# A graph layer and a top-2 mixture of experts in one kernel: second LayerNorm and router logits in two groups per batch, a tanh softmax, one W1 copy, other distances between the steps

## The chip, the core and the metric

The kernel runs on one core of a Trainium2 chip. The metric is the time of one execution on the device in microseconds (us). The kernel before took 1587.04 us, the median of 3 runs (1585.16 to 1590.18).

## What is computed

Cut from the reference; x has 6250 rows of 256, there are 100,000 edges sorted by destination, all float32:

```python
h   = layernorm(x)
agg = segment_sum(h[src], dst) / max(degree, 1)
x   = x + concat([h, agg], axis=1) @ W.T + b
y0  = layernorm(x)                       # then a second one inside the experts' block
mu, var = mean(y0), mean((y0 - mu)**2)
xn  = (y0 - mu) * rsqrt(var + EPS) * gamma + beta
logits = xn @ Wr + br                    # 8 experts
top_vals, top_idx = top_k(logits, 2)
w   = softmax(top_vals)                  # of two values
for e in range(8):                       # exact gelu; W1 256x512, W2 512x256
    y_e = gelu(xn @ W1[e] + b1[e]) @ W2[e] + b2[e]
    y   = y + y_e * w_full[..., e]
x   = x + y
```

## The kernel before, in words

**Rows in slots, edges in steps.** The 6250 nodes stand in 49 slots of 128. The edges are worked in 830 steps (`STEPS`) of 128 edges. In a step POOL issues one gather of 128 rows of h (L522) into a ring of 17 buffers, PE multiplies a one-hot matrix with it (two matmuls, L592), and DVE adds the product to the slot's sum (L906). DVE writes the one-hot matrices (L796) twice per 17 steps. When a slot is complete, its mean, product with W, first sum and statistics follow over the next 9 steps.

**Batches.** Slots are routed in 13 batches (`SIZES`), large ones first and ones of 1 at the end. After a batch's last slot come the second LayerNorm (`sqrt` L452, `xn` L459), a transpose and two matmuls per slot for the logits (L634, L639), `route_choice`, the ranks on PE (L648 to L652), `route_places` and `tile_list`, each at a set number of steps after the one before. Then POOL scatters each slot's normalised rows twice (once per chosen expert) into a queue in DRAM (L529).

**Tiles.** 105 tiles (0 to 104) of 128 queued rows go through their expert, each with a step at which it begins (`begin_at`), 6 steps apart (`PACE`) while gathers run and 4 afterwards. Below, **T** is a tile's two transposes (L661), **H** the product with W1 (8 calls, L670), **Y** the one with W2 (L683). SP fetches a tile's rows 6 steps before it begins (`FETCH`, L398). ACT copies the expert's W1 into a buffer (L483), copies T's result (L487), applies Gelu (L493) and scales the output by the weight (L497). DVE reads a tile's token numbers and weights from the fetched rows (the **row** step, L961 to L963, which raises `row_up`) and adds b2 to Y's result (the **yb** step, L970). POOL adds the tile's output rows to `out` with an accumulating scatter (L540), `10 + AHEAD` steps after the tile began; each waits until the one before it has landed.

**What sets the order.** There is no scheduler: each engine runs a loop over the steps and issues, in every step, what the tables of numbers name for it, in the order of the code. So each engine works strictly in that order, and past the last gather (step 829) a step is only a place in it. Two such places matter below. SP's fetch of tile j waits for T and the row step of tile j-2, since there are two row buffers:

```python
                qt_up.wait(sp, j - 2)
                row_up.wait(sp, j - 2)
                row = sp.value_load(off_i[0:1, cell(j):cell(j) + 1], ...)
                sp.dma_start(qrow[h], queue[ds(row, P), :]).then_inc(s_row[h], 16)
```

And on DVE the row step of tile j stands 5 steps after its beginning, the yb step 7 steps after, so that past the last gather the order is yb of j-1, row of j, yb of j. Before the first tile of the last batch (tile 88) SP also writes 9 blocks of padding rows (L386, L387), two steps after the last batch's `tile_list`, and waits for them.

## Time and profile before

The profiled execution took 1585.06 us, and its span, first to last instruction, is 1583.4 us. By stretch (busy us of each engine; the clock is TensorE's mean granted clock, 1.00 being its upper level):

| us from the start | what runs | PE | DVE | ACT | POOL | clock |
|---|---|---|---|---|---|---|
| 0 to 58.2 | first LayerNorm, tables | 15.1 | 52.1 | 28.3 | 19.8 | 1.00 |
| 58.2 to 1419.5 | the 830 gathers, with tiles 0 to 77 | 1069.9 | 675.6 | 384.8 | 1056.2 | 0.87 |
| 1419.5 to 1494.3 | routing of the last batches, tiles to 87 | 53.2 | 25.7 | 40.2 | 22.0 | 0.84 |
| 1494.3 to 1583.4 | the last batch's tiles, 88 to 104 | 70.2 | 15.1 | 48.8 | 27.8 | 0.94 |

A tile is put into the stretch in which it goes through PE, the two around a boundary roughly. PE, DVE, ACT, POOL and SP are the five engines. An engine that is busy for most of a stretch need not bound it: what counts is which wait ends last there.

### The profile page before, as it was taken

Reading aid. Unit: us, or ns where it says so; the run is one execution under the profiler, and the core shown is the slowest. Engines: PE = TensorE matmul, PEld = TensorE weight load, DVE = VectorE, ACT = ScalarE, POOL = GpSimd, SP = SyncE. Lnnn points to the kernel's source line nnn. Section 1 sums busy time; section 2 is a strip of 40 time slices with the busy share of each in tenths; the row PEclk is TensorE's granted clock in tenths of the full one; section 3 lists DMA queues with packets and bytes.
Section 4 is the critical chain, followed back from the end, with each engine's and each line's share of the span. In section 5 each row is a group of like instructions: output and inputs, shape, how many; then the busy total and the mean of one; then the engine's idle time right before and its main releaser. Section 6 shows DMA issues by size and latency. Waiting matters only on the chain.

```text
span 1583.4 us, 22146 instructions
## 1 busy us (share of the span) xinstructions
PE 1208.5 (76%) x5524; PEld 894.9 (57%) x5524; DVE 768.6 (49%) x2569; ACT 502.1 (32%) x1086; POOL 1125.7 (71%) x1049
## 2 busy tenths in 40 slices
PE   2376886778689876978688869958879778778686
PEld 1143354555367654766466647726657567567575
DVE  9544356444545463546354634544634546463221
ACT  3300031212024421343034313503524334355464
POOL 3577777777777777777777777777777777772233
PEclk9987897887679986999699979978989889788899
DMA  8966553444345444544344444544544444442333
GB/s 265 314 196 185 155 180 119 123 115 119 115 124 130 117 117 121 129 120 109 110 134 115 123 115 121 125 106 124 127 117 117 129 118 114 122 124 41 77 55 50
DMA packets 127418, 202.56 MB, mean 128 GB/s; under 512 B 23484, under 2 KB 94964, under 8 KB 127168
## 3 DMA queue, kind: packets, MB, share of 16 engines
q0 software_dynamic: 60336, 136.52, 33.9%
q1 hardware_dynamic: 63428, 63.29, 13.0%
q10 hardware_dynamic: 3532, 1.34, 0.3%
q8 instruction: 49, 0.80, 0.2%
q14 instruction: 73, 0.60, 0.1%
HBM read 153.66 MB, written 48.21 MB: 127 GB/s over the span
## 4 chain that ended last, share of the span: by engine, by line
PE 37%; POOL 19%; DMA 15%; issue 12%; DVE 11%; ACT 5%; DVEq 1%; SPq 1%; ACTq 0%; POOLq 0%
PE psum L592 13%; POOL work L522 12%; DMA work<-h_rows,srcs 10%; PE psum L670 6%; PE psum L683 6%; PE psum L605 5%; POOL queue L529 4%; DMA out_dram<-expert_buf,tok_idx 3%; POOL out_dram L540 3%; DVE acc L906 3%; PE psum L639 1%; PE psum L606 1%; ACT pay L459 1%; PE psum L616 1%; ACT region L426 1%
## 5 line engine op out<-in xcount | busy, mean ns | idle before, releaser
L522 POOL DMA_INDIRECT work<-h_rows,srcs x830 | 834.1, 1005 | 265.0 <-issue 189.8
L592 PE MATMUL psum<-work 128*128 128x257 f32 x1660 | 575.7, 460 | 250.4 <-DMA work<-h_rows,srcs 180.9
L906 DVE TENSOR_TENSOR acc<-acc,psum 128x257 f32 x830 | 350.0, 422 | 610.8 <-PE psum L592 565.3
L592 PEld LDWEIGHTS psum<-work 128*128 128x128 f32 x1660 | 311.5, 217 | 431.0 <-DMA work<-h_rows,srcs 278.4
L540 POOL DMA_INDIRECT out_dram<-expert_buf,tok_idx x105 | 172.2, 1640 | 133.7 <-ACT expert_buf L497 67.9
L670 PE MATMUL psum<-expert_buf 128*128 128x128 f32 x1680 | 221.5, 288 | 11.7 <-issue 11.7
L670 PEld LDWEIGHTS psum<-expert_buf 128*128 128x128 f32 x1680 | 213.8, 203 | 22.0 <-issue 18.5
L683 PE MATMUL psum<-region,expert_buf 128*128 x840 | 217.4, 406 | 5.1 <-ACT expert_buf L493 3.6
L683 PEld LDWEIGHTS psum<-region,expert_buf 128*128 128x128 f32 x840 | 165.5, 207 | 29.9 <-issue 8.5
L796 DVE TENSOR_TENSOR work<-iota,rel 128x1152 f32<-128x1152 f32 x98 | 126.8, 1294 | 54.3 <-issue 30.0
L493 ACT ACTIVATE expert_buf<-psum,b_col 128x128 f32<-128x128 f32 x420 | 119.9, 368 | 93.8 <-PE psum L670 92.2
L437 ACT ACTIVATE acc<-acc,rdeg 128x256 f32<-128x256 f32 x49 | 25.0, 511 | 352.2 <-DVE rdeg L912 351.6
L529 POOL DMA_INDIRECT queue<-pay,place_i x98 | 99.6, 1017 | 30.8 <-issue 29.0
L497 ACT ACTIVATE expert_buf<-expert_buf,wcol 128x256 f32<-128x256 f32 x105 | 53.4, 508 | 207.2 <-DVE expert_buf L970 207.1
L483 ACT COPY expert_buf<-region 128x1024 f32 x105 | 110.5, 1052 | 4.3 <-issue 3.9
L605 PE MATMUL psum<-wgt,pair_t 128*128 128x256 f32 x392 | 108.8, 428 | 0.8 <-ACT pair_t L441 0.8
L605 PEld LDWEIGHTS psum<-wgt,pair_t 128*128 128x128 f32 x392 | 86.3, 221 | 16.9 <-ACT pair_t L441 1.4
L970 DVE TENSOR_TENSOR expert_buf<-psum,b_bc 128x256 f32<-128x256 f32 x105 | 44.2, 421 | 103.3 <-PE psum L683 95.9
L487 ACT COPY expert_buf<-psum 128x256 f32<-128x256 f32 x105 | 39.3, 375 | 172.4 <-PE psum L661 172.2
L661 PE MATMUL psum<-ident,expert_buf 128*128 128x128 f32 x210 | 44.6, 297 | 12.7 <-DMA expert_buf<-queue 11.2
L441 ACT COPY pair_t<-psum 128x512 f32<-128x512 f32 x49 | 28.7, 586 | 66.2 <-PE psum L600 66.1
L639 PEld LDWEIGHTS psum<-wr_sb,xn_t 128*128 128x128 f32 x196 | 30.5, 216 | 27.1 <-ACT xn_t L468 26.3
(196 smaller groups left out, 777.0 us busy)
## 6 DMA issues: line engine op xcount, KB each, us to landing
expert_buf<-queue SPq DMA_DIRECT2D x105, 130.0 KB, 2.4
work<-h_rows,srcs POOLq DMA_INDIRECT x830, 2.8
region<-in_L_ffn_W_dram SPq DMA_DIRECT2D x16, 512.0 KB, 6.2
h_rows<-region SPq DMA_DIRECT2D x7, 896.0 KB, 4.4
x_rows<-region SPq DMA_DIRECT2D x7, 896.0 KB, 11.9
own<-h_rows SPq DMA_DIRECT2D x49, 128.0 KB
own<-x_rows SPq DMA_DIRECT2D x49, 128.0 KB
out_dram<-acc SPq DMA_DIRECT2D x49, 128.0 KB, 2.7
```

The lines of the kernel that those rows point to most:

```text
L483: w1c_up.up(act.copy(w1_now[j % 2], w1_sb[:, ds(e, 1), :, :].rearrange("p a c h -> p (a c) h")))
L493: i = act.activation(gel[j % 2][:, k * P:(k + 1) * P], banks(j)[1][:, k * P:(k + 1) * P], ACT.Gelu, bias=b1_col[:, ds(e + k * X, 1)])
L497: ys_up.up(act.activation(ysb[j % YB], ysb[j % YB], ACT.Identity, scale=wcol[:, j % YB:j % YB + 1]))
L522: pool.indirect_dma_start(grow[:, t % RING, 0:D], None, h_rows, bass.IndirectOffsetOnAxis(srcs[:, t:t + 1], 0)).then_inc(got[t % RING], 16)
L529: pool.indirect_dma_start(queue, bass.IndirectOffsetOnAxis(place_i[:, b % 2, n % 2, n // 2:n // 2 + 1], 0), pay[:, b % 2, n // 2, :], None ...
L540: pool.indirect_dma_start(out, bass.IndirectOffsetOnAxis(tok_idx[:, j % YB:j % YB + 1], 0), ysb[j % YB], None, compute_op=ALU.add).then_in ...
L592: summed.up(pe.matmul(STEP_BANKS[t % BANKS][:, 0:GW], hot[:, k, :], grow[:, t % RING, :], start=True, stop=True))
L605: pe.matmul(PAIR[:, 0:D], pair_t[:, c * P:(c + 1) * P], wgt[:, c, :], start=(c == 0), stop=False)
L670: i = pe.matmul(banks(j)[1][:, units], w1_now[j % 2][:, c, units], xt[j % 2][:, c * P:(c + 1) * P], start=(c == 0), stop=(c == DC - 1))
L683: i = pe.matmul(banks(j)[2][:, 0:DO], gel[j % 2][:, k * P:(k + 1) * P], w2_sb[:, ds(e, 1), k, :].rearrange("p a o -> p (a o)"), start=(k = ...
L796: hot_up.up(dve.tensor_tensor(hot[:, k0:k0 + n, :], iota[:, :].unsqueeze(1).broadcast_to([P, n, P]), rel[:, first:first + n].unsqueeze(2). ...
L906: added.up(dve.tensor_tensor(sums, sums, STEP_BANKS[t % BANKS][:, 0:GW], ALU.add))
```

## The change

- `SIZES` is another table of 49 slots, `PACE` is 7, and past the last gather tiles stand 3 steps apart instead of 4.
- The second LayerNorm and the logits of a batch are done in two groups: all slots but the last 17 steps earlier, and the last slot at the old place. `route_choice` comes at a fixed 16 steps after the batch's last slot.
- The softmax of the two values is written with `tanh(d/2)`: three DVE operations go, and ACT uses Tanh for Exp.
- There is one W1 buffer instead of two; ACT fills it at the step at which the tile begins, not two before.
- On PE, H moves from 2 steps after the beginning to 3, and in the code ahead of T.
- There are seven output buffers instead of three, and the accumulating scatter stands 25 steps after the tile began instead of 20. Where that is past step 829, it stands 11 steps after. The scatters into the queue are set from `PLACES` by a similar rule.
- The padding rows, the fetch's distance and waits, and the row and yb steps of DVE keep their rules.

The core of the diff:

```diff
-    YB = 3
-    AHEAD = 10
+    YB = 7
+    AHEAD = 15
     FETCH = 6
-    PACE = 6
-    SIZES = [6, 6, 6, 6, 5, 5, 4, 3, 3, 2, 1, 1, 1]
+    PACE = 7
+    SIZES = [6, 6, 6, 5, 5, 5, 4, 3, 3, 2, 2, 1, 1]
...
+    GROUPS = [g for b, (lo, hi) in enumerate(BATCHES) for g in ((b, lo, hi - 1), (b, hi - 1, hi)) if g[1] < g[2]]
...
+    def logits_at(t):
+        return [r for _, lo, hi in GROUPS for r in range(lo, hi) if hi * STEPS // NT - 1 + 13 + 2 * (r - lo) == t]
...
-    CHOICE = [after(b, 15 + 2 * size(b)) for b in range(NB)]
+    CHOICE = [after(b, 16) for b in range(NB)]
...
-    SCATTER = [t + AHEAD for t in LISTS]
+    SCATTER = [t + AHEAD if t + AHEAD < STEPS else max(t + 3, STEPS) for t in PLACES]
...
-                t = max(t, begin_at[-1] + (PACE if begin_at[-1] + PACE < STEPS else 4))
+                t = max(t, begin_at[-1] + (PACE if begin_at[-1] + PACE < STEPS else 3))
             begin_at.append(t)
-    END = begin_at[-1] + 12 + AHEAD
+    SENT_AT = [t + 10 + AHEAD if t + 10 + AHEAD < STEPS else max(t + 11, STEPS) for t in begin_at]
+    END = SENT_AT[-1] + 2
...
-                ex_up.up(act.activation(ex[:, 0:n], dif[:, 0:n], ACT.Exp))
-            for j in begins(t + 2):
+                ex_up.up(act.activation(half[:, 0:n], dif[:, 0:n], ACT.Tanh, scale=0.5))
+            for j in begins(t):
...
-                hid_up.wait(act, j - 2)
+                hid_up.wait(act, j - 1)
                 e = expert[batch_of(j)][j - UPTO[batch_of(j)]]
-                w1c_up.up(act.copy(w1_now[j % 2], w1_sb[:, ds(e, 1), :, :].rearrange("p a c h -> p (a c) h")))
+                w1c_up.up(act.copy(w1_now, w1_sb[:, ds(e, 1), :, :].rearrange("p a c h -> p (a c) h")))
...
-            for j in begins(t - 10 - AHEAD):
+            for j in [i for i in range(ALL_TILES) if SENT_AT[i] == t]:
...
+            for j in begins(t - 3):
+                w1c_up.wait(pe, j)
...
             for j in begins(t):
                 pe.wait_ge(s_row[j % 2], 16 * (j // 2 + 1))
...
-            for j in begins(t - 2):
-                w1c_up.wait(pe, j)
...
-        d_own.then(dve.tensor_scalar(wa[:, 0:n], ex[:, 0:n], 1.0, None, ALU.add))
-        d_own.then(dve.reciprocal(wa[:, 0:n], wa[:, 0:n]))
-        d_own.then(dve.tensor_tensor(wb[:, 0:n], ex[:, 0:n], wa[:, 0:n], ALU.mult))
```

**PE, past the last gather.** An odd tile uses psum0 to psum2 and an even one psum5 to psum7, for T, H and Y in this order. Before, T and H are L661 and L670, Y is L683 (an ISA row loads the expert's address):

```order
L661 MATMUL psum0<-ident,expert_buf 128x128 x2
L670 MATMUL psum1<-expert_buf 128x128 x8
L683 ISA
L683 MATMUL psum7<-region,expert_buf 128x256
...
L661 MATMUL psum5<-ident,expert_buf 128x128 x2
L670 MATMUL psum6<-expert_buf 128x128 x8
```

In the change H is L667, T is L678 and Y is L690:

```order
L667 MATMUL psum1<-expert_buf 128x128 x8
L678 MATMUL psum5<-ident,expert_buf 128x128 x2
L690 ISA
L690 MATMUL psum7<-region,expert_buf 128x256
...
L667 MATMUL psum6<-expert_buf 128x128 x8
L678 MATMUL psum0<-ident,expert_buf 128x128 x2
```

Before, a tile's T and H stand together and the Y of the tile before follows. Now the order is H of tile j, T of j+1, Y of j-1: each T has moved ahead of a Y that it used to follow, and stands one H behind the Y before it.

**DVE, after the last batch's tile list** (which ends with the memset of zcol). Before, row steps are L961 to L963 and yb steps L970; psum2 is an odd tile's Y and psum7 an even one's:

```order
L877 MEMSET zcol 128x1
L961 CAST tok_idx<-expert_buf 128x1
L962 TENSOR_SCALAR wcol<-expert_buf,eq_ 128x1
L963 TENSOR_SCALAR wcol<-wcol,expert_buf 128x1
L970 ISA
L970 TENSOR_TENSOR expert_buf<-psum2,b2_bc 128x256
L961 CAST tok_idx<-expert_buf 128x1
L962 TENSOR_SCALAR wcol<-expert_buf,eq_ 128x1
L963 TENSOR_SCALAR wcol<-wcol,expert_buf 128x1
L323 TENSOR_LOAD ew_i
L970 ISA
L970 TENSOR_TENSOR expert_buf<-psum7,b2_bc 128x256
```

In the change the row step is L965 to L967 and the yb step L974:

```order
L881 MEMSET zcol 128x1
L965 CAST tok_idx<-expert_buf 128x1
L966 TENSOR_SCALAR wcol<-expert_buf,eq_ 128x1
L967 TENSOR_SCALAR wcol<-wcol,expert_buf 128x1
L974 ISA
L974 TENSOR_TENSOR expert_buf<-psum7,b2_bc 128x256
L965 CAST tok_idx<-expert_buf 128x1
L966 TENSOR_SCALAR wcol<-expert_buf,eq_ 128x1
L967 TENSOR_SCALAR wcol<-wcol,expert_buf 128x1
L974 ISA
L974 TENSOR_TENSOR expert_buf<-psum2,b2_bc 128x256
```

Before, the first row step behind the list is that of tile 85; now it is that of tile 84, and the row step of 85 stands behind the yb step of 84. SP fetches tiles 86 and 87 on those two row steps, and writes the padding rows after it has fetched 87.

**POOL, around the last gather.** Before, gathers are L522, scatters into the queue L529 and accumulating scatters L540:

```order
L540 DMA out_dram<-expert_buf,tok_idx 6400x256
L522 DMA work<-h_rows,srcs 128x256 x6
L540 DMA out_dram<-expert_buf,tok_idx 6400x256
L522 DMA work<-h_rows,srcs 128x256 x2
L529 DMA queue<-pay,place_i 51584x260 x2
L540 DMA out_dram<-expert_buf,tok_idx 6400x256 x3
L529 DMA queue<-pay,place_i 51584x260 x2
L540 DMA out_dram<-expert_buf,tok_idx 6400x256 x4
L529 DMA queue<-pay,place_i 51584x260 x2
L540 DMA out_dram<-expert_buf,tok_idx 6400x256 x21
```

In the change they are L529, L536 and L547:

```order
L547 DMA out_dram<-expert_buf,tok_idx 6400x256
L529 DMA work<-h_rows,srcs 128x256 x6
L536 DMA queue<-pay,place_i 51584x260
L547 DMA out_dram<-expert_buf,tok_idx 6400x256 x3
L536 DMA queue<-pay,place_i 51584x260 x5
L547 DMA out_dram<-expert_buf,tok_idx 6400x256 x3
L536 DMA queue<-pay,place_i 51584x260
L547 DMA out_dram<-expert_buf,tok_idx 6400x256
L536 DMA queue<-pay,place_i 51584x260
L547 DMA out_dram<-expert_buf,tok_idx 6400x256 x22
```

Ahead of the last gather stood 92 scatters and 77 accumulating scatters; now 90 and 76 stand there, and 8 and 29 behind it.

## Rows read from the trace of the kernel before

**Rows 1.** Groups on POOL: count | busy us, mean ns | idle before, releasers:

```profile
L522 POOL DMA_INDIRECT work<-h_rows,srcs x830 | 834.1, 1005 | 265.0 <-issue 189.8 <-PE psum L592 60.0 <-DMA h_rows<-region 12.4
L540 POOL DMA_INDIRECT out_dram<-expert_buf,tok_idx x105 | 172.2, 1640 | 133.7 <-ACT expert_buf L497 67.9 <-DMA out_dram<-expert_buf,tok_idx 38.9 <-issue 26.9
L529 POOL DMA_INDIRECT queue<-pay,place_i x98 | 99.6, 1017 | 30.8 <-issue 29.0 <-DVE place_i L843 1.2 <-DMA out_dram<-expert_buf,tok_idx 0.6
```

**Rows 2.** Timeline of POOL: start, duration, what, idle before and its releaser:

```profile
58.19 1.91 POOL L522 DMA_INDIRECT work<-h_rows,srcs  x1 [12.36 <-DMA h_rows<-region]
...
252.50 1.00 POOL L529 DMA_INDIRECT queue<-pay,place_i  x1 [1.23 <-DVE place_i L843]
...
1418.49 0.95 POOL L522 DMA_INDIRECT work<-h_rows,srcs  x1 [0.30 <-issue]
```

**Rows 3.** Timeline of PE in the even part of the end:

```profile
1509.26 0.38 PE L661 MATMUL psum<-ident,expert_buf 128*128 128x128 f32 x2
...
1512.01 1.89 PE L683 MATMUL psum<-region,expert_buf 128*128 x8
1513.74 0.38 PE L661 MATMUL psum<-ident,expert_buf 128*128 128x128 f32 x2
```

**Rows 4.** Timeline of DVE there, one yb step and the end of a row step:

```profile
1514.05 0.42 DVE L970 TENSOR_TENSOR expert_buf<-psum,b_bc 128x256 f32<-128x256 f32 x1 [3.56 <-PE psum L683]
...
1514.75 0.21 DVE L963 TENSOR_SCALAR wcol<-wcol,expert_buf 128x1 f32<-128x1 f32 x1
```

**Rows 5.** SP's next fetch; SP's longest wait, 1441 to 1580; fetches' median time to landing:

```profile
1515.76 0.34 SPq L398 DMA_DIRECT2D expert_buf<-queue  x1
...
SPq L28 <- DVE wcol L963: 88.7, 21, 10.0
...
expert_buf<-queue SPq DMA_DIRECT2D x15, 130.0 KB, 2.0
```

**Rows 6.** Timeline of PE where a Y directly follows a T:

```profile
1471.36 0.43 PE L661 MATMUL psum<-ident,expert_buf 128*128 128x128 f32 x2
1471.62 1.94 PE L683 MATMUL psum<-region,expert_buf 128*128 x8
```

**Rows 7.** Timeline of DVE, the end of the last batch's list:

```profile
1476.05 0.06 DVE L877 MEMSET zcol<- 128x1 f32 x1
```

**Rows 8.** Timeline of SP's queue: fetch of tile 87, padding rows, fetches from tile 88:

```profile
1477.83 0.35 SPq L398 DMA_DIRECT2D expert_buf<-queue  x1
1479.01 8.10 SPq L386 DMA_DIRECT2D queue<-padrow  x8
...
1491.73 4.33 SPq L398 DMA_DIRECT2D expert_buf<-queue  x3
```

**Rows 9.** Timeline of PE: a Y after a wait; T of tiles 87, 88, 90, 104:

```profile
1423.57 3.62 PE L683 MATMUL psum<-region,expert_buf 128*128 x8
...
1479.95 0.69 PE L661 MATMUL psum<-ident,expert_buf 128*128 128x128 f32 x2 [4.61 <-DMA expert_buf<-queue]
...
1494.29 0.69 PE L661 MATMUL psum<-ident,expert_buf 128*128 128x128 f32 x2 [5.15 <-DMA expert_buf<-queue]
...
1504.78 0.38 PE L661 MATMUL psum<-ident,expert_buf 128*128 128x128 f32 x2
...
1567.76 0.38 PE L661 MATMUL psum<-ident,expert_buf 128*128 128x128 f32 x2
```

**Rows 10.** Timeline of POOL at the end, accumulating scatters of tiles 89 and 104:

```profile
1511.51 1.55 POOL L540 DMA_INDIRECT out_dram<-expert_buf,tok_idx  x1 [3.02 <-DMA out_dram<-expert_buf,tok_idx]
...
1579.72 1.56 POOL L540 DMA_INDIRECT out_dram<-expert_buf,tok_idx  x1 [3.40 <-issue]
```

**Rows 11.** Stretch, length, busy us of PE, PEld, DVE, ACT, POOL, PE clock, DMA share, GB/s:

```profile
60.00:180.00 120.00, 77.68 (x234) 47.26 (x234) 53.52 (x120) 4.89 (x9) 92.26 (x92) 0.82 0.68 218
180.00:1419.00 1239.00, 992.25 (x4520) 732.00 (x4519) 620.54 (x2044) 379.38 (x811) 961.68 (x908) 0.87 0.46 122
```

**Rows 12.** Group of ACT's table loads ahead of Exp:

```profile
L474 ACT ACT_TABLE_LOAD x13 | 16.7, 1283 | 0.2
```

More of the change, by code:

```diff
@@ L155, in build @@
     served = sb("served", [P, X + 1])
-    small = sb("small", [P, 8, BM])
-    u1, sd2, rr, nm, dif, ex, wa, wb = (small[:, n, :] for n in range(8))
+    small = sb("small", [P, 6, BM])
+    u1, sd2, rr, nm, dif, half = (small[:, n, :] for n in range(6))
     lg, top = sb("lg", [P, BM, X]), sb("top", [P, BM, X])
@@ L233, in build @@
         xt[h], o = at(eflat, o, D)
-        w1_now[h], o = at(eflat, o, DC, H)
         gel[h], o = at(eflat, o, H)
+    w1_now, o = at(eflat, o, DC, H)
     for h in range(YB):
@@ L281, in ends, with slot_batch @@
         return [r for r in range(NT) if (r + 1) * STEPS // NT - 1 == t]
+    def slot_batch(r):
+        return next(b for b in range(NB) if r < BATCHES[b][1])
+    GROUPS = [g for b, (lo, hi) in enumerate(BATCHES) for g in ((b, lo, hi - 1), (b, hi - 1, hi)) if g[1] < g[2]]
     def closes(t):
-        return [b for b, (_, hi) in enumerate(BATCHES) if hi * STEPS // NT - 1 == t]
+        return [g for g, (_, _, hi) in enumerate(GROUPS) if hi * STEPS // NT - 1 == t]
+    def logits_at(t):
+        return [r for _, lo, hi in GROUPS for r in range(lo, hi) if hi * STEPS // NT - 1 + 13 + 2 * (r - lo) == t]
     def size(b):
@@ L480, in scalar_stream @@
                     expert[batch_of(j)] = experts(act, "a", batch_of(j))
-                hid_up.wait(act, j - 2)
+                hid_up.wait(act, j - 1)
                 e = expert[batch_of(j)][j - UPTO[batch_of(j)]]
-                w1c_up.up(act.copy(w1_now[j % 2], w1_sb[:, ds(e, 1), :, :].rearrange("p a c h -> p (a c) h")))
-            for j in begins(t):
+                w1c_up.up(act.copy(w1_now, w1_sb[:, ds(e, 1), :, :].rearrange("p a c h -> p (a c) h")))
                 qt_up.wait(act, j)
-                hid_up.wait(act, j - 2)
                 xt_up.up(act.copy(xt[j % 2], banks(j)[0][:, 0:D]))
@@ L652, in tensor_stream @@
                 rank_up.up(pe.matmul(ROUTE[:, 384:384 + n * X].rearrange("p (a b) -> p a b", a=n), ones_b[:, :], both[:, 0:n, :], start=True, stop=True))
+            for j in begins(t - 3):
+                w1c_up.wait(pe, j)
+                xt_up.wait(pe, j)
+                gel_up.wait(pe, before(j))
+                for k in range(HC):
+                    units = slice(k * P, (k + 1) * P)
+                    for c in range(DC):
+                        i = pe.matmul(banks(j)[1][:, units], w1_now[:, c, units], xt[j % 2][:, c * P:(c + 1) * P],
+                                      start=(c == 0), stop=(c == DC - 1))
+                hid_up.up(i)
             for j in begins(t):
@@ L662, in tensor_stream @@
                 qt_up.up(i)
-            for j in begins(t - 2):
-                w1c_up.wait(pe, j)
-                xt_up.wait(pe, j)
-                gel_up.wait(pe, before(j))
-                for k in range(HC):
-                    units = slice(k * P, (k + 1) * P)
-                    for c in range(DC):
-                        i = pe.matmul(banks(j)[1][:, units], w1_now[j % 2][:, c, units], xt[j % 2][:, c * P:(c + 1) * P],
-                                      start=(c == 0), stop=(c == DC - 1))
-                hid_up.up(i)
             for j in begins(t - 6):
```

103 lines of the change are left out of this document (51 added, 52 removed).

## The prediction

> **What bounds the kernel now.** I read the groups of instructions on POOL first, then POOL's timeline from its first gather to its last, and then the end, engine by engine.
>
> Until the last gather it is POOL's issue. The 830 gathers take 1005 ns each and nearly all have 0.30 us of idle ahead of them [rows 1]. From the first at 58.19 to the end of the last at 1419.44 [rows 2] the only longer gap on POOL is 1.23 us ahead of a scatter, once; so PE, DVE and ACT set nothing in these 1361 us as long as POOL isn't held up. The mean lies above the 0.95 us of the last gather [rows 2]: 830 x 0.055 = 46 us is in gathers that were held longer, as the 1.91 us of the first.
>
> Behind the last gather, 164 us are left, and here the waits are chains between engines. To the end of the last batch's list, 1476.11 [rows 7], it is routing mixed with tiles, 56.7 us. From there to T of tile 88, 1494.29 [rows 9], it is 18.2 us, of which the padding rows take most: SP begins them at 1479.01 and can fetch tile 88 at 1491.73, 12.72 us later [rows 8]. Then come 17 tiles. T of tile 91 starts at 1509.26 and T of 92 at 1513.74 [rows 3]: 4.48 us a tile. POOL's accumulating scatters, each waiting for the landing of the one before, run from 1511.51 to 1579.72 in 15 intervals of 4.55 us [rows 10]. So two chains of equal length stand side by side there, PE with its fetches and the scatters.
>
> The fetch is close to being a third. Y of tile 90 ends at 1513.90 [rows 3]; the yb step starts at 1514.05 and the row step of tile 91 behind it ends at 1514.96 [rows 4]; SP issues the fetch of tile 93 at 1515.76, 0.80 us later, and such a fetch lands 2.0 us after its 0.34 us of issue [rows 5], at 1518.10. In 1441 to 1580 SP waited 21 times for that row step, 88.7 us in all [rows 5]. From the end of a Y to the next possible T on fetched rows this is 0.15 + 0.91 + 0.80 + 2.34 = 4.20 us. Before, a T, an H and a Y stand between the two on PE, the 4.48 us of one tile, and the chain just fits.
>
> **The change part by part.**
>
> *Before the last gather.* Two scatters and one accumulating scatter are moved behind it: 2 x (1.017 + 0.30) + 1.640 + 0.30 = 4.6 us that POOL no longer issues first [rows 1]. The two groups, the tanh and the distance of 7 act on engines that POOL covers; if the cover fails, POOL waits, which happens when PE is 17 steps behind. The logits of the first group now fall just behind the one-time products for b1, where PE is late, and I allow 0 to 4 us. The 46 us of held gathers depend on what runs beside them; I allow 6 us either way. Taken: -4.6.
>
> *Last gather to the end of the last list.* H, Y and T that stand in between are as many as before, give or take one. The built program has a table load ahead of Tanh in the first two batches only, so Exp's load and the reload for Gelu behind it fall away, 2 x 1.28 us [rows 12], though the first may be partly covered. `route_choice` no longer queues behind a yb step, but the list now queues behind one more. Taken: -2, bounds -10 and +6.
>
> The Trainium skill ("ScalarE: Activation LUTs", section "Table sets: the hidden batching unit") lists tanh in the sets of exp and of sigmoid and not in that of gelu. By that, Tanh would cost the loads that Exp cost, and this term would be 0. No run shows yet which is so. The page says that a switch costs 2.66 us, the drain with it; the row has 1.28 for the load.
>
> *List to T of tile 88.* Now the first row step behind the list is tile 84's. So from the list's end come: the row step, some 0.6 of the 0.91 that it and the yb step took, SP and landing 0.80 + 2.34, T of 86 and Y of 84, yb and row of 85 (0.15 + 0.91), SP 0.80, and 1.18 from the fetch of 87 to the padding rows (1477.83 to 1479.01), then 12.72 and 2.34. T and Y take 2.20 us where one follows the other at the upper clock [rows 6]. Behind a wait of several us a Y took 3.62 instead of 1.89 and a T 0.69 instead of 0.38 [rows 3, 9], so 4.2 at the lower one, and PE has waited here for the list: I take 4.2. Sum 26.0 us against 18.2: +7.8 (+5.8 at the upper clock).
>
> *T of 88 to T of 90.* T and Y at the lower clock 4.2, then 4.20 to the next T: 8.4 us, against 10.5, from 1494.29 to 1504.78 [rows 9]: -2.1.
>
> *T of 90 to T of 104.* This is the term that decides. On PE, T of j+2 stands right ahead of Y of j, and between Y of j-1 and that T there is one H (2 us). The fetch for T of j+2 waits for the row step of j, that queues on DVE behind the yb step of j-1, and that waits for Y of j-1. So Y, yb, row, fetch, T, Y is now a closed chain with one turn per tile: 2.20 + 4.20 = 6.40 us. The H hides in it; the scatters' 4.55 does too, and the seven output buffers have nothing to hold back. 14 turns are 89.6 us; before, 1504.78 to 1567.76 was 63.0 [rows 9]: +26.6. If the landing is as short as T of 87 had it, 1477.83 to 1479.95, a turn is 6.2.
>
> The Trainium skill ("DMA: Bandwidth & Descriptors", section "Rules for kernel authors") says to issue a DMA early and wait late, so that its fixed cost is covered; that rule speaks against this edit, which takes the cover away. Its section "Anatomy of one DMA" gives about 2.0 us as the fixed cost on POOL's path; with 2.0 for the 2.34 here a turn would be 6.06, and the time some 5 us less. The rows decide.
>
> *The clock in these turns.* PE works 4.2 of 6.4 us, two thirds. From 60 to 180, where it was busy for 77.7 of 120, the granted clock was 0.82; from 180 to 1419, with 992 of 1239, 0.87 [rows 11]. With levels of 0.5 and 1, 0.82 and 0.87 mean the lower level for 36% and 26% of the time. A turn at the lower level costs 2.0 us more in T and Y. Taken 30%: 14 x 0.30 x 2.0 = +8.4; bounds 0 and +28.
>
> *Behind T of 104.* One Y more stands there, mostly beside a scatter: +1.
>
> *Sum*: -4.6 - 2 + 7.8 - 2.1 + 26.6 + 8.4 + 1 = +35.1 us. On the profiled execution's own 1585.06 that is 1620.2. Its time is 2.0 below the median of the three runs, so against that median: 1622.
>
> **The rivals.**
>
> *The scatters as the only chain (faster).* If fetches kept up, seven buffers and the later scatters would let POOL run its 29 accumulating scatters one behind the other from the last gather on: 29 x 4.55 = 132, plus 3.7 behind the last, ends near 1415 + 1 + 136 = 1552, 31 us faster, 1556 by the median. It decides if T of 88 comes early enough that its output is ready after 12 scatters, 55 us past the last gather. The list alone ended at 56.7 and the padding rows come behind it, which speaks against it.
>
> *The turns are hidden (no change).* If the fetch of j+2 were issued ahead of the yb step it queues behind, the end would keep 4.5 us a tile: 35.1 - 26.6 - 8.4 leaves 0, 1587. The order of DVE in the change speaks against it, and SP's 88.7 us of waits for that row step.
>
> *The lower clock throughout (slower still).* Every turn at the lower level, 8.4 us: +28 instead of +8.4, 1642. For it speaks that one wait of about 5 us was enough at tile 88 [rows 9]; against it, that at the lower level PE has hardly any idle time left in a turn.
>
> **How the numbers follow.** About 0.3% is what a measurement of this kernel can tell from no change, 5 us. The forecast has a chance of 0.78, the lower clock throughout 0.09, hidden turns 0.06, the scatters alone 0.07. The first two are slower by over 0.3% (0.87), the third within it (I put 0.06), the fourth faster (0.07). For the range: below, no loss by the clock and turns of 6.2 give 1622 - 8.4 - 2.8, and 9 more for the stretch to the list and POOL's phase, 1602; above, a clock twice as costly and 8 for the rest, 1638. Inside are about 8 in 10; the two rivals below 1602 hold 0.13 and the high clock cost a little.
>
> **What would show it.** In the profile after: the last gather ends near 1415, with POOL's gaps still 0.30; no table load between `route_choice` and the weights in the last batches; T of 88 near 1495; from there T to T 6.4 us or a little more, each T with a wait for the fetch of about 2 us ahead of it, SP waiting for the row step every time, and POOL's scatters waiting for ACT and not for the one before. I am wrong if T to T is 4.5, or if T of 88 comes 20 us earlier.

## The result and the profile after

The changed kernel takes 1616.02 us (median of 9 runs) against 1585.64 for the kernel before (10 runs): a ratio of 1.0185, 95% interval 1.0164 to 1.0206, 30 us slower. A second comparison gave 1.0178 (1.0141 to 1.0215). So 1622 was 6 us too high, and the sign and the range held.

Two executions of the changed kernel were profiled, with spans of 1606.5 and 1620.4 us; their mean, 1613.5, stands 30.1 above the span of the trace before. The program is the same in both, so the difference between them is a measure of chance, and the table below gives both. In line numbers after, row step L965 to L967, yb L974, H L667, T L678, Y L690, W1 copy L492, data copy L494, Gelu L500, Tanh L483, fetch L408, padding rows L396 and L397, gather L529, accumulating scatter L547.

The turn of the end, in the first trace. Timeline of PE (start, duration, what, idle before and its releaser), for [rows 3, 9]:

```profile
1529.06 0.44 PE L678 MATMUL psum<-ident,expert_buf 128*128 128x128 f32 x2 [2.10 <-DMA expert_buf<-queue]
1529.33 1.94 PE L690 MATMUL psum<-region,expert_buf 128*128 x8
...
1535.18 0.69 PE L678 MATMUL psum<-ident,expert_buf 128*128 128x128 f32 x2 [2.12 <-DMA expert_buf<-queue]
1535.66 3.36 PE L690 MATMUL psum<-region,expert_buf 128*128 x8
```

What stands between that Y and the next T, on DVE (yb, then the end of the row step) and on SP (the fetch), for [rows 4, 5]:

```profile
1531.41 0.42 DVE L974 TENSOR_TENSOR expert_buf<-psum,b_bc 128x256 f32<-128x256 f32 x1 [5.18 <-PE psum L690]
...
1532.12 0.21 DVE L967 TENSOR_SCALAR wcol<-wcol,expert_buf 128x1 f32<-128x1 f32 x1
...
1533.13 0.34 SPq L408 DMA_DIRECT2D expert_buf<-queue  x1
```

Y ends at 1531.27, yb starts 0.14 later, the row step ends at 1532.33, SP issues the fetch 0.80 later, and T starts 2.05 behind that issue: 3.91 us, link by link the chain of the prediction, with PE idle for 2.12 us ahead of T. The waits of the end say the same: SP's own (1441 to 1606), then those of POOL and PE (1414 to 1606), as releaser, us in total, times, longest:

```profile
SPq L28 <- DVE wcol L967: 116.5, 19, 11.2
...
POOL out_dram L547 <- ACT expert_buf L504: 105.5, 19, 10.5
...
PE psum L678 <- DMA expert_buf<-queue: 50.0, 19, 6.5
```

The accumulating scatters, which before went one behind the other's landing [rows 10], now wait for ACT's scaled output (L504), which stands behind yb and so behind that tile's Y.

Behind the list: SP's fetch of tile 87, the padding rows' first issue, the fetches from tile 88, and on PE T of tiles 86 and 88 with the Y behind the first, for [rows 8, 9]:

```profile
1472.81 0.35 SPq L408 DMA_DIRECT2D expert_buf<-queue  x1
1473.99 0.35 SPq L396 DMA_DIRECT2D queue<-padrow  x1
...
1485.01 1.55 SPq L408 DMA_DIRECT2D expert_buf<-queue  x2
...
1466.60 0.69 PE L678 MATMUL psum<-ident,expert_buf 128*128 128x128 f32 x2 [5.47 <-DMA expert_buf<-queue]
1467.09 3.51 PE L690 MATMUL psum<-region,expert_buf 128*128 x8
...
1487.18 0.69 PE L678 MATMUL psum<-ident,expert_buf 128*128 128x128 f32 x2 [6.51 <-DMA expert_buf<-queue]
```

The last gather and the end of the last list in the first trace, and the same two in the second, for [rows 2, 7]:

```profile
1412.17 0.95 POOL L529 DMA_INDIRECT work<-h_rows,srcs  x1 [0.30 <-issue]
...
1462.97 0.06 DVE L881 MEMSET zcol<- 128x1 f32 x1
```

```profile
1423.49 0.95 POOL L529 DMA_INDIRECT work<-h_rows,srcs  x1 [0.30 <-issue]
...
1476.03 0.06 DVE L881 MEMSET zcol<- 128x1 f32 x1
```

The prediction's sum, term by term (us against the trace before):

| term | predicted | first trace | second trace |
|---|---|---|---|
| end of the last gather | -4.6 | -6.3 | +5.0 |
| from there to the end of the last list | -2 | -6.8 | -5.0 |
| list to T of 88 | +7.8 | +6.0 | +6.1 |
| T of 88 to T of 90 | -2.1 | -1.4 | -1.3 |
| T of 90 to T of 104, clock included | +35.0 | +30.8 | +31.5 |
| behind T of 104 | +1 | +0.8 | +0.6 |
| sum | +35.1 | +23.1 | +37.0 |

Against the trace before, the whole cost is in the 14 turns; the other terms together are -7.7 and +5.5, near zero in the mean, and the one that differs between the two traces lies in POOL's gathers.

### The profile page after: what moved, and what is told of

It reads as the page before. It is cut to its first block, busy times and chain, and to the rows that moved or that the text cites. A ratio compares the mean times of both kernels' runs of the same rounds, so it can differ in the third digit from the quotient of the medians.

```text
span 1606.5 us, 22069 instructions
## 1 busy us (share of the span) xinstructions
PE 1210.1 (75%) x5524; PEld 898.1 (56%) x5524; DVE 767.5 (48%) x2574; ACT 501.9 (31%) x1094; POOL 1124.4 (70%) x1049
## 4 chain that ended last, share of the span: by engine, by line
PE 35%; POOL 21%; DMA 15%; issue 12%; DVE 9%; ACT 5%; SPq 1%; DVEq 1%; ACTq 0%; POOLq 0%
POOL work L529 14%; PE psum L599 12%; DMA work<-h_rows,srcs 11%; PE psum L690 8%; PE psum L667 6%; POOL queue L536 4%; PE psum L612 3%; POOL out_dram L547 3%; DMA expert_buf<-queue 2%; DVE acc L910 2%; PE psum L646 1%; PE psum L613 1%; ACT expert_buf L500 1%; PE psum L678 1%; DMA out_dram<-expert_buf,tok_idx 1%
## 5 line engine op out<-in xcount | busy, mean ns | idle before, releaser
L529 POOL DMA_INDIRECT work<-h_rows,srcs x830 | 833.4, 1004 | 265.2 <-issue 189.5
L547 POOL DMA_INDIRECT out_dram<-expert_buf,tok_idx x105 | 171.6, 1634 | 152.1 <-ACT expert_buf L504 106.7
L690 PE MATMUL psum<-region,expert_buf 128*128 x840 | 231.1, 425 | 11.2 <-ACT expert_buf L500 8.2
L667 PE MATMUL psum<-expert_buf 128*128 128x128 f32 x1680 | 220.8, 288 | 2.6 <-ACT expert_buf L492 2.4
L667 PEld LDWEIGHTS psum<-expert_buf 128*128 128x128 f32 x1680 | 216.3, 204 | 10.6 <-ACT expert_buf L492 3.2
L690 PEld LDWEIGHTS psum<-region,expert_buf 128*128 128x128 f32 x840 | 174.6, 215 | 49.5 <-issue 22.6
L500 ACT ACTIVATE expert_buf<-psum,b_col 128x128 f32<-128x128 f32 x420 | 120.2, 370 | 168.3 <-PE psum L667 168.0
L536 POOL DMA_INDIRECT queue<-pay,place_i x98 | 99.7, 1017 | 36.4 <-issue 29.3
L492 ACT COPY expert_buf<-region 128x1024 f32 x105 | 110.3, 1051 | 31.4 <-PE psum L667 27.7
L974 DVE TENSOR_TENSOR expert_buf<-psum,b_bc 128x256 f32<-128x256 f32 x105 | 44.2, 421 | 146.0 <-PE psum L690 133.4
L494 ACT COPY expert_buf<-psum 128x256 f32<-128x256 f32 x105 | 39.0, 371 | 237.8 <-PE psum L678 236.9
L612 PE MATMUL psum<-wgt,pair_t 128*128 128x256 f32 x392 | 102.5, 409 | 2.7 <-ACT pair_t L451 2.5
L612 PEld LDWEIGHTS psum<-wgt,pair_t 128*128 128x128 f32 x392 | 80.4, 206 | 18.1 <-ACT pair_t L451 5.1
L504 ACT ACTIVATE expert_buf<-expert_buf,wcol 128x256 f32<-128x256 f32 x105 | 53.5, 509 | 95.4 <-DVE expert_buf L974 95.2
L678 PE MATMUL psum<-ident,expert_buf 128*128 128x128 f32 x210 | 44.8, 297 | 50.5 <-DMA expert_buf<-queue 50.5
L678 PEld LDWEIGHTS psum<-ident,expert_buf 128*128 128x128 f32 x210 | 28.9, 152 | 63.1 <-DMA expert_buf<-queue 54.9
```

Of the source, the lines that this page charges most:

```text
L492: w1c_up.up(act.copy(w1_now, w1_sb[:, ds(e, 1), :, :].rearrange("p a c h -> p (a c) h")))
L500: i = act.activation(gel[j % 2][:, k * P:(k + 1) * P], banks(j)[1][:, k * P:(k + 1) * P], ACT.Gelu, bias=b1_col[:, ds(e + k * X, 1)])
L529: pool.indirect_dma_start(grow[:, t % RING, 0:D], None, h_rows, bass.IndirectOffsetOnAxis(srcs[:, t:t + 1], 0)).then_inc(got[t % RING], 16)
L536: pool.indirect_dma_start(queue, bass.IndirectOffsetOnAxis(place_i[:, b % 2, n % 2, n // 2:n // 2 + 1], 0), pay[:, b % 2, n // 2, :], None ...
L547: pool.indirect_dma_start(out, bass.IndirectOffsetOnAxis(tok_idx[:, j % YB:j % YB + 1], 0), ysb[j % YB], None, compute_op=ALU.add).then_in ...
L612: pe.matmul(PAIR[:, 0:D], pair_t[:, c * P:(c + 1) * P], wgt[:, c, :], start=(c == 0), stop=False)
```

## The experiments

The theory: the turn is the closed chain Y, yb, row, fetch, T, Y, closed because the row step of a tile stands behind the yb step of the tile before it on DVE, and T ahead of Y on PE. The rivals: the single W1 copy, PE's clock, or the scatters set the turn. Ratios are to the kernel before on the same chip.

**Four steps between the tail's tiles again.**

```
-                t = max(t, begin_at[-1] + (PACE if begin_at[-1] + PACE < STEPS else 3))
+                t = max(t, begin_at[-1] + (PACE if begin_at[-1] + PACE < STEPS else 4))
```

> The changed kernel with tiles 4 steps apart past the last gather instead of 3; nothing else. Theory (closed chain Y, yb, row, fetch, T, Y with one turn per tile): with 4 steps PE's order becomes T of j, Y of j-1, H of j, T of j+1, so a fetch has two Ys to land behind, the turn falls from 6.7 us (T of 90 at 1496.3 to T of 104 at 1590.1) to 4.5 to 4.6, set by PE or by the accumulating scatters, and about 14 x 2.1 = 30 us come back. The order of SP changes with it: the padding rows stand ahead of the fetch of tile 87, so T of 88 may come some 8 us sooner, near 1479. Time 1570 to 1585. Rival (the one W1 copy and its wait for the H before it make the turn long): the turn stays over 6 us and the time at 1608 to 1618.

Measured: 1579.98 us, ratio 0.995 (0.9932 to 0.9969). All of the loss is gone with one number, but not all of it in the turns: 14 of them take 72.8 us instead of 93.8, and the last list ends 40.2 us past the last gather instead of 49.9 and 51.7, some 10 us that I had not expected. T of 88 stands at 1482.1, not 1479. The turn is 5.20, not the 4.5 of the kernel before, so something else comes next.

**The row step two steps earlier on DVE.**

```
-            for j in begins(t - 5):      # vector_stream, the row step
+            for j in begins(t - 3):
```

> The changed kernel with DVE's row step 3 steps after the tile's beginning instead of 5; nothing else, so PE, ACT and the distance of 3 stay. Theory (closed chain): the row step of tile j now stands ahead of the yb step of j-1, the fetch of j+2 is issued one tile earlier, the waits of T for a fetch go, and a turn is 4.1 to 4.6 us, by PE's work or by the scatters' chain of 4.55. T of 88 a few us sooner too, since SP need not wait for yb of 84 ahead of the padding rows. Time 1568 to 1585. Rival (W1 copy, or the clock, makes the turn long): the turn stays over 6 us, time 1608 to 1618.

Measured: 1573.31 us, ratio 0.9909 (0.9879 to 0.9939), with the tiles still three steps apart. The row step now stands ahead of that yb step. Timeline of PE, T to T, then of POOL's accumulating scatters in the same stretch, then the windows view of it (stretch, length, busy us of PE, PEld, DVE, ACT, POOL, PE clock, DMA share, GB/s):

```profile
1510.95 0.38 PE L678 MATMUL psum<-ident,expert_buf 128*128 128x128 f32 x2
...
1514.68 0.38 PE L678 MATMUL psum<-ident,expert_buf 128*128 128x128 f32 x2
...
1515.28 1.55 POOL L547 DMA_INDIRECT out_dram<-expert_buf,tok_idx  x1 [3.00 <-DMA out_dram<-expert_buf,tok_idx]
1519.86 1.56 POOL L547 DMA_INDIRECT out_dram<-expert_buf,tok_idx  x1 [3.02 <-DMA out_dram<-expert_buf,tok_idx]
...
1496.00:1548.00 52.00, 51.86 (x360) 48.98 (x361) 12.34 (x56) 40.09 (x98) 16.48 (x11) 1.00 0.39 62
```

PE goes from T to T in 3.73 us without a gap and at the upper clock, and with a single W1 buffer. So neither the copy nor PE's own work set the 6.7. The end is now the scatters' alone: 16 intervals between tiles 88 and 104 are 75.2 us, 4.70 each.

**T behind Y on PE.** The block of T stands behind that of Y in the step, so that Y no longer waits for a T on fetched rows; DVE's order stays.

```
-            for j in begins(t):          # PE, T: the whole block, from here ...
...
             for j in begins(t - 6):      # PE, Y
...
+            for j in begins(t):          # ... to here
```

> The changed kernel with T put behind Y in PE's code; DVE, ACT, SP and the distance of 3 stay. Theory (closed chain): the order on PE is H, Y, T, the fetch of j+2 has a T, an H and a Y to hide behind as before the change, one turn of the chain is spread over two tiles (4.2 + T 0.4 + 0.5 for the copy + H 1.9 + Y 1.9 = 8.9), so 4.5 us a tile; time 1570 to 1587. Rival (the row step's place alone, or W1, sets the turn): it stays over 6 us, time 1608 to 1618.

Measured: 1578.37 us, ratio 0.9951 (0.993 to 0.9971), a turn of 4.73. The chain can be opened at either of its two orders, PE's or DVE's.

**The kernel before with three steps.** One number in the other direction, with two W1 buffers, three output buffers and Exp:

```
-                t = max(t, begin_at[-1] + (PACE if begin_at[-1] + PACE < STEPS else 4))
+                t = max(t, begin_at[-1] + (PACE if begin_at[-1] + PACE < STEPS else 3))
```

> The kernel before with one digit changed: tiles 3 steps apart past the last gather instead of 4. Theory (closed chain): 3 steps alone put Y of j-2 behind T of j on PE, with two W1 buffers, three output buffers and the softmax by Exp; the turn becomes 6.2 to 6.8 us, 14 turns cost 24 to 32 us more, and the time is 1608 to 1620. Rival (the turn needs the one W1 copy, or H ahead of T): the turn stays at 4.5 and the time at 1580 to 1592.

Measured: 1626.07 us, ratio 1.0249 (1.0219 to 1.028). A turn on PE with its Y at the lower clock, T to T 7.82; the one behind it took 6.19, as short as in the changed kernel:

```profile
1543.58 0.69 PE L661 MATMUL psum<-ident,expert_buf 128*128 128x128 f32 x2 [2.15 <-DMA expert_buf<-queue]
1544.05 3.33 PE L683 MATMUL psum<-region,expert_buf 128*128 x8
...
1551.40 0.44 PE L661 MATMUL psum<-ident,expert_buf 128*128 128x128 f32 x2 [2.23 <-DMA expert_buf<-queue]
```

The mean turn is 6.69, that of the changed kernel 6.70. The three steps alone close the chain; none of the other parts of the change is needed for it. The time is 6 us above the range that was expected, and not by the turns: 14 take 93.7 us, 30.7 more than before. From the last gather to the end of the last list it is 67.6 us, against 56.7 in the kernel before. So the distance of three costs some 11 us there too, as in the changed kernel with four steps against three.

**A longer link.** Three additions more between yb and row:

```
             for j in begins(t - 5):
+                if j >= ALL_TILES - 17:
+                    for _ in range(3):
+                        d_own.then(dve.tensor_tensor(pair_t[:, 0:D], pair_t[:, 0:D], pair_t[:, D:2 * D], ALU.add))
```

> The changed kernel with three extra additions of 128x256 on the vector engine ahead of the row step of each of the last 17 tiles, results into a scratch that nothing reads any more, each waiting for the one before. A 128x256 addition of this engine took 0.42 us in the trace, so the link between the bias step and the row step grows by about 1.3 us. Theory (closed chain Y, yb, row, fetch, T, Y sets the turn): each of the 14 turns between T of tile 90 and T of tile 104 goes from 6.70 to about 8.0 us, and the kernel gets 19 to 22 us slower than the changed kernel, near 1636, a ratio near 1.032. Rival (TensorE's own 4.1 us of work at the upper clock and the lower clock behind its gaps, or the scatters at 4.7 us, set the turn): the vector engine is idle for more than half of each turn, so nothing moves, 1616.

Measured: 1658.34 us, ratio 1.0438 (1.0398 to 1.0478): 42 us over the changed kernel, twice the 19 to 22. The mean turn is 9.65, 2.95 more. DVE's additions; a T with the Y behind it on PE, the end of the row step, SP's fetch and the next T; then the windows of the 14 turns here (first) and in the changed kernel (second, from its own trace):

```profile
1527.55 1.35 DVE L963 TENSOR_TENSOR pair_t<-pair_t 128x256 f32<-128x256 f32 x3
...
1522.96 0.69 PE L678 MATMUL psum<-ident,expert_buf 128*128 128x128 f32 x2 [3.31 <-DMA expert_buf<-queue]
1523.44 3.62 PE L690 MATMUL psum<-region,expert_buf 128*128 x8
...
1529.31 0.21 DVE L970 TENSOR_SCALAR wcol<-wcol,expert_buf 128x1 f32<-128x1 f32 x1
...
1530.33 0.34 SPq L408 DMA_DIRECT2D expert_buf<-queue  x1
...
1533.01 0.69 PE L678 MATMUL psum<-ident,expert_buf 128*128 128x128 f32 x2 [3.25 <-DMA expert_buf<-queue]
...
1504.00:1639.00 135.00, 82.88 (x364) 71.36 (x364) 30.48 (x98) 42.45 (x99) 22.78 (x15) 0.76 0.18 29
```

```profile
1500.00:1590.00 90.00, 59.01 (x343) 51.73 (x342) 11.55 (x52) 39.67 (x92) 21.78 (x14) 0.92 0.25 41
```

The additions took the 1.35 us that were expected of them. Of the other 1.6, 1.1 are T and Y: from the start of T to the end of Y it is 3.78 us in the mean of the 14 turns, against 2.70 in the changed kernel, since Y is at the lower clock in nearly all of these turns, and there in 4 of 14. The last 0.5 stand between the row step's end and T, 3.41 us against 2.94, that is, in SP's fetch and its landing; why these rows came later was not taken apart. The chain is confirmed; its price was taken at the clock of the shorter gap, and with the longer gap PE was granted the lower clock far more often.

**What sets 5.20 at four steps.** My first answer was the one W1 buffer: H, Gelu, W1 copy, data copy, H. I moved the Gelu out of that:

```
-            for j in begins(t - 3):      # scalar stream, Gelu; with four steps
+            for j in begins(t - 4):
```

> The changed kernel with the tail's tiles four steps apart (the earlier run: a turn of 5.20 us, 1580) and, on top, ACT's Gelu step of a tile one step later, so that ACT makes the next tile's W1 copy and data copy ahead of this tile's Gelu. Theory (with one W1 copy a second chain, H of a tile, its Gelu 1.14, the next W1 copy 1.04, the data copy, the next H, sets 5.20): taking the Gelu out of that chain leaves about 4.1 us, and the next bound is the chain of accumulating scatters at 4.70 us, as with the early row step; 14 turns at 0.5 us less are 7 us, near 1573. Rival (the 5.20 is set by TensorE, the fetches or the scatters): no change, 1580, or slower, since Y waits for a later Gelu.

Measured: 1616.54 us, ratio 1.0169 (1.0131 to 1.0208), some 36 us slower than with four steps alone: 23 in the 14 turns (96.0 for 72.8), 14 between the last gather and T of tile 90 (86.0 for 72.4). The expectation fell. Timeline of ACT (W1 copy, Gelu), then of PE, here:

```profile
1526.83 1.04 ACT L492 COPY expert_buf<-region 128x1024 f32 x1 [5.28 <-PE psum L667]
...
1528.04 1.14 ACT L500 ACTIVATE expert_buf<-psum,b_col 128x128 f32<-128x128 f32 x4
...
1524.75 1.95 PE L667 MATMUL psum<-expert_buf 128*128 128x128 f32 x16
...
1529.34 1.99 PE L690 MATMUL psum<-region,expert_buf 128*128 x8 [2.42 <-ACT expert_buf L500]
```

H ends at 1526.70, both copies and then the Gelu follow, and Y at 1529.34 waits for the Gelu, and the next H for Y: 6.41 a turn at the upper clock, 6.86 in the mean. At four steps PE's list has Y of a tile ahead of H of the next, which I had missed; the copies had simply been put into that chain. With four steps alone the same reading gives H, Gelu, Y, H. Timeline of PE and ACT there:

```profile
1522.07 1.95 PE L667 MATMUL psum<-expert_buf 128*128 128x128 f32 x16
...
1525.45 1.99 PE L690 MATMUL psum<-region,expert_buf 128*128 x8 [1.21 <-ACT expert_buf L500]
1527.27 1.95 PE L667 MATMUL psum<-expert_buf 128*128 128x128 f32 x16
...
1524.15 1.14 ACT L500 ACTIVATE expert_buf<-psum,b_col 128x128 f32<-128x128 f32 x4 [2.44 <-PE psum L667]
...
1526.10 0.40 ACT L494 COPY expert_buf<-psum 128x256 f32<-128x256 f32 x1
```

The data copy is done at 1526.50 and H starts at 1527.27, right behind Y: the copies have 0.77 us to spare. Two runs on that reading. Half of each W1 copied in the last 17 tiles:

```
-                w1c_up.up(act.copy(w1_now, w1_sb[:, ds(e, 1), :, :].rearrange("p a c h -> p (a c) h")))
+                part = 1 if j >= ALL_TILES - 17 else DC
+                w1c_up.up(act.copy(w1_now[:, 0:part, :], w1_sb[:, ds(e, 1), 0:part, :].rearrange("p a c h -> p (a c) h")))
```

> Four steps between the tail's tiles (turn 5.20 us), and ACT copies only half of each W1 for the last 17 tiles (the other half stays that of an earlier tile, so their values are left wrong). It tells apart two readings of the 5.20. First reading (H, its Gelu, the one W1 buffer's copy 1.04, the data copy, the next H): the copy falls by 0.5 us and the turn with it, to 4.7, and 14 turns give 7 us, near 1573. Second reading (with four steps PE's list has Y of a tile ahead of H of the next, so H 1.95, Gelu 1.14, Y 1.99 and the next H follow one another, 5.20 with two hand-overs of 0.15; the data copy is done 0.77 us before that H starts): the turn stays 5.20, near 1580.

And H one step earlier, ahead of that Y:

```
-            for j in begins(t - 3):      # PE, H; with four steps
+            for j in begins(t - 2):
```

> Four steps between the tail's tiles, and PE's H step one step earlier, so that H of a tile stands ahead of Y of the tile before it. Second reading (H, Gelu, Y, H in PE's order set 5.20): that chain is open, and what is left are H 1.95, Gelu 1.14, W1 copy 1.04, data copy 0.36 and some 0.3 of hand-overs, 4.8 us, or the scatters' 4.70: a turn of 4.7 to 4.9, 4 to 7 us faster than with four steps alone, near 1575. First reading (the W1 copy's chain set 5.20): the turn stays 5.20, near 1580.

Measured: with half the copy 1581.53 us and a turn of 5.20, unchanged; with the early H a turn of 4.70. The second reading holds. Timeline of PE with the early H:

```profile
1521.14 2.02 PE L667 MATMUL psum<-expert_buf 128*128 128x128 f32 x16 [0.63 <-ACT expert_buf L492]
1523.00 1.89 PE L690 MATMUL psum<-region,expert_buf 128*128 x8
...
1525.74 2.02 PE L667 MATMUL psum<-expert_buf 128*128 128x128 f32 x16 [0.63 <-ACT expert_buf L492]
```

Here H does wait for the W1 copy, 0.63 us. The time didn't follow, though: 1583.15 us, ratio 0.9975 (0.9954 to 0.9996), no gain where 4 to 7 us were expected. In its trace the turns give 7 us (65.8 for 14, against 72.8), and the stretch from the last gather to T of tile 88 takes 9 more (71.0 against 61.9). The early H changes PE's list in that stretch too; what there waits for it was not taken apart and stays open.

**Exp in place of Tanh, twice.** The softmax as before, everything else as changed; the second time beside the changed kernel itself.

```
-                ex_up.up(act.activation(half[:, 0:n], dif[:, 0:n], ACT.Tanh, scale=0.5))
+                ex_up.up(act.activation(ex[:, 0:n], dif[:, 0:n], ACT.Exp))
...
+        d_own.then(dve.tensor_scalar(wa[:, 0:n], ex[:, 0:n], 1.0, None, ALU.add))
+        d_own.then(dve.reciprocal(wa[:, 0:n], wa[:, 0:n]))
+        d_own.then(dve.tensor_tensor(wb[:, 0:n], ex[:, 0:n], wa[:, 0:n], ALU.mult))
```

> The changed kernel with the softmax of two by Exp, add, reciprocal, multiply and subtract as before, and everything else as changed. It prices the Tanh alone. Theory: per batch an Exp table load comes back (1.28 us) and a Gelu table load behind it, and three small vector instructions of about 0.2 us; only those behind the last gather count, 1 to 3 us, near 1618, so that most of the 13 us that the changed kernel gained ahead of the last list come from its groups, steps and scatters. Rival (the Tanh gave most of that gain): 6 to 13 us slower than the changed kernel, 1622 to 1629.

> The kernel with the softmax by Exp again, beside the changed kernel on the same chip. In the first trace of it the stretch from the last gather's end to the end of the last list took 57.8 us against 49.9 with Tanh, with four table loads of 1.28 us around the two last batches' Exp (5.1 us) and six small vector instructions more (1.2 us); the comparison of times could not tell 1 us from 7. Theory (the loads lie on the path of the last two batches, and only there): 5 to 8 us slower than the changed kernel, a ratio to it near 1.004, and the stretch takes 56 to 59 us again. Rival (the loads are hidden and the stretch was long by chance): equal times within 2 us, and the stretch near 50.

> The changed kernel as it stands, once more, as the partner of the next run on the same chip, and for a second trace of it. Expected: a ratio of 1.0185 as before. It also tells how far the first trace's times are its own: the last gather ended there at 1413.1, and in four traces of kernels that share this stretch with it at 1414.5, 1419.7, 1420.3 and 1422.4; theory: that end scatters by some 9 us from execution to execution with the count of POOL transfers that took over 1.2 us instead of 0.95 (54 to 62 of 830 there), so that the 6.3 us that the first trace shows ahead of the last gather are mostly chance; here it should stand at 1413 plus about 0.9 us for each such transfer beyond 54. Rival: the change moved it by 6 us, and it stands within 1 us of 1413.

Measured: 1619.66 us, ratio 1.0194 (1.0164 to 1.0224), then 1619.08, 1.02 (1.0178 to 1.0222), beside 1616.21, 1.0178, for the changed kernel. By the ratios Exp is 1.4 and 3.5 us slower, each with 6 to 7 us of uncertainty, so the times can't tell 0 from 8 us and don't bear out the 5 to 8 us that were expected. The traces say more. From the last gather's end to the end of the last list it is 57.8 and 59.4 us with Exp, and 49.9, 51.7 and 50.2 in the three traces with Tanh and the same order (changed, again, longer link). Timeline of ACT with Exp, table loads in that stretch:

```profile
1422.67 1.28 ACT L483 ACT_TABLE_LOAD   x1
1426.25 1.28 ACT L500 ACT_TABLE_LOAD   x1
...
1457.00 1.28 ACT L483 ACT_TABLE_LOAD   x1
1459.84 1.28 ACT L500 ACT_TABLE_LOAD   x1
```

None of these four stands in the trace of the changed kernel. They are 5.1 us of the 8, and the six small instructions that DVE does more for the two batches are about 1.2. A switch costs little more than its load: the copy ahead of the second load ends at 1426.22 and Gelu starts at 1427.54, 1.32 us. So Tanh is worth some 8 us in this stretch; that the whole kernel gains as much was not shown.

The gathers' end in the second trace came even later than expected, 1424.4 against 1420. The groups of gathers in the two traces of the changed kernel, first and second, for [rows 1]:

```profile
L529 POOL DMA_INDIRECT work<-h_rows,srcs x830 | 833.4, 1004 | 265.2 <-issue 189.5 <-PE psum L599 61.9 <-DMA h_rows<-region 12.4
```

```profile
L529 POOL DMA_INDIRECT work<-h_rows,srcs x830 | 844.2, 1017 | 265.5 <-issue 186.8 <-PE psum L599 63.7 <-DMA h_rows<-region 12.8
```

10.8 us more busy time in the same 830 instructions, and equal idle time: with a first gather 0.5 us later (58.67 for 58.19) that is the 11.3 us between the two ends. In all twelve traces of kernels with the changed kernel's list on POOL up to there (all but the two with the code before) the end lies between 1412.8 and 1424.4, mean 1418.8; in the two with the code before, 1419.4 and 1420.9.

**The best version.** The early row step, and the addresses of the padding rows copied right behind the last update of the counters and not behind the list, with SP issuing the nine rows ahead of the fetch of tile 87:

```
-            if t == LISTS[NB - 1] + 2:
-                list_up.wait(sp, NB - 1)
+            if t == PLACES[NB - 1]:
+                pslot_up.wait(sp)
...
         d_own.then(dve.tensor_tensor(carry[:, :], carry[:, :], total[:, :], ALU.add))
+        if b == NB - 1:
+            pslot_up.up(dve.tensor_copy(pslot_i[:, :], carry[0:1, :]))
```

> The early row step (earlier run: 1573.3) and, on top, the nine padding rows are written earlier: their eight addresses are copied right behind the last update of the counters, not behind the tile list, and SyncE issues them ahead of the fetch of tile 87. Theory (the 24 us between the end of the list and T of tile 88 hold the 8.1 us of SyncE's nine issues and the landing of the last one, one behind the other): the padding rows start near 1465 instead of 1472.3, the fetch of tile 88 goes out near 1477.5 instead of 1484.8, T of tile 88 stands near 1479.6 instead of 1486.9, and the accumulating scatters, which then run 4.7 us apart from there, end some 7 us sooner: near 1566. Rival (the accumulating scatters of tiles 82 to 87 or the fetch of tile 87, now 2 us later, take the gain): 1571 to 1574.

Measured: 1566.62 us, ratio 0.9876 (0.984 to 0.9912), the fastest of all, 1.2% below the kernel before. Timeline of SP, then of PE at T of tiles 87 and 88:

```profile
1453.56 8.23 SPq L396 DMA_DIRECT2D queue<-padrow  x8
...
1463.10 15.39 SPq L408 DMA_DIRECT2D expert_buf<-queue  x5
...
1465.37 0.69 PE L678 MATMUL psum<-ident,expert_buf 128*128 128x128 f32 x2 [6.93 <-DMA expert_buf<-queue]
...
1473.02 0.38 PE L678 MATMUL psum<-ident,expert_buf 128*128 128x128 f32 x2
```

T of 87 pays for the padding rows now, and T of 88 waits for nothing. Of the 15.6 us between the spans with the early row step alone (1579.6) and this one (1564.0), 9.6 are an earlier last gather, on a list of POOL that is the same up to there, so I take them for chance; from the last gather on it is 151.2 against 157.2, 6.0 us, as the medians say (6.7) and as expected.

## Why the prediction was right

*The turns* were the step that decided, and it held: the chain, its links and what opens it. Its length at the upper clock was put at 6.40 and is 6.2, the lower of the two values given, since the fetch landed sooner (T 2.05 behind the issue, not 2.34). The 6.06 worked out beside it, with 2.0 for the landing, was not reached: the shortest of the 28 turns of both traces is 6.12.

*The clock in these turns.* A share of 30% was taken from windows far away, and 4 of 14 turns fell to the lower level. That 4 of 14 is so near 30% is luck as far as these runs show: the windows hold other work, and between the changed kernel and the longer link the granted clock fell from 0.92 to 0.76 with PE busy for nearly the same share of the turns (66% and 61%). The cost of one was put at 2.0 and is 1.6: Y 3.36 for 1.94 and T 0.69 for 0.44 with their overlap. So four are 6.4 us, and all that stands over 14 turns of 6.2 is 7.0 and 7.7 us, not 8.4. Together the two are the 4 us by which +35.0 was too much.

*The lower clock throughout*, a rival, did not come true, but the longer link shows how near it was: with 3.1 to 4.2 us of idle time ahead of T, not 2.1 to 2.6, nearly every turn is at that level.

*List to T of 88.* Of 26.0 us, 24.1 came. PE was indeed at the lower clock at T of 86 and Y behind it (1466.60 to 1470.60, 4.0 against 4.2). What was too long is the padding rows: from their first issue to the fetch of tile 88 it was 11.02 (1473.99 to 1485.01), not the 12.72 of before.

*Last gather to the end of the last list.* -2 against -5.0 and -6.8: inside the bounds, but the term was mis-sized, in two ways that work against each other. I counted the two table loads of the last batch; those of the batch before stand in the same stretch, behind the last gather too, and tiles' Gelu wait behind them. And I put nothing for the distance of three in this stretch, which costs some 11 us there: with four steps it is 40.2 us in the changed kernel and 56.7 in the kernel before, with three 49.9 and 51.7, and 67.6. So the other parts of the change are worth some 16 us here, and the distance takes more than half of that back. The step on the Trainium skill ("ScalarE: Activation LUTs", section "Table sets: the hidden batching unit") is answered by the runs: Tanh needs no load beside Gelu here. In the whole trace of the changed kernel there are 2 loads ahead of 13 Tanh, as the built program had it:

```profile
L483 ACT ACT_TABLE_LOAD x2 | 2.6, 1283 | 0.0
```

With Exp there are 13, and 33 ahead of Gelu instead of 22. The term 0 that the prediction worked out from that page of the Trainium skill would have been the worse one. The two groups have a price in loads that the prediction did not name: 21 ahead of Sqrt instead of 12, so that all loads together fall from 49 to 46 only.

*Before the last gather.* By the ends alone -4.6 can't be confirmed: they lie 11 us apart in two traces of the same program, so the first trace's -6.3 is no confirmation. But the groups of gathers (in [rows 1] and above) split the stretch. From the start of the first gather to the end of the last, less the busy time of the gathers themselves, it is 527.2 us before (1419.44 - 58.19 - 834.1) and 521.5 and 521.6 in the two traces: 5.6 us less in both, the three instructions and the wait of 1.23 us that is no longer there. In all twelve traces with the new list it is 520.1 to 526.3, in the two with the code before 527.2 and 530.2. So the term came, and what hides it is the gathers' own time, 833.4 to 844.2 us in the twelve, 834.1 and 831.3 in the two with the code before. Whether the change makes the gathers longer, two traces can't show.

*T of 88 to T of 90* and *behind T of 104* came within 1 us, the first partly by luck. It was worked out as T, Y and a fetch, but T of 90 did not wait for its fetch: it stands behind H of 89, and that H waited for the one W1 copy. Timeline of PE, first trace:

```profile
1494.44 2.02 PE L667 MATMUL psum<-expert_buf 128*128 128x128 f32 x16 [1.32 <-ACT expert_buf L492]
```

T of 90 follows at 1496.30, with no wait of its own.

*The scatters as the only chain*, the faster rival, failed by its own condition: T of 88 stood 74 us past the last gather in the changed kernel, not under 55. With the turn opened the scatters do become the bound, as the early row step shows, from tile 88 on.

## What to carry to other kernels

Fewer steps between iterations of a software pipeline can close a chain that was open. Where a prefetch waits for a small instruction on one engine, look at what stands ahead of it in that engine's list one iteration earlier, and follow it around; if it comes back within one iteration, its whole length is the turn, however idle the engines are. Here every run that kept both orders had this turn, and changing either order ended it. Moving the small instruction ahead of the one it queues behind cost nothing and turned 1.9% slower into 0.9% faster. And one trace is one draw: a term of 5 us ahead of a noisy stretch needs several.

## What the hardware showed that I had not expected

The clock that PE is granted went with the gap ahead of its work: with 2.1 to 2.6 us of idle ahead of T (changed kernel) 4 of 14 turns fell to the lower level in either trace; with 3.1 to 4.2 us (longer link) all 14 Ys behind such a gap took 2.60 to 3.62 us instead of 1.94, and the granted clock of the stretch fell from 0.92 to 0.76. So 1.35 us on DVE cost 2.95 a turn, 1.1 of it by this clock.

The same 830 gathers took 833 us of POOL in one execution of the changed kernel and 844 in another, with the same program and the same gaps between them. In the twelve traces with this list 54 to 63 of them took over 1.2 us instead of 0.95. What holds these was not tried.
